# Issuing the loads from ScalarE's queue instead of SyncE's in a two-layer graph attention kernel

### What is the reference?

```python
h = jnp.maximum(_layernorm(x), 0.0)                     # x: 64 graphs x 128 rows x 384, f32
x = x + L0(h, adj)                                      # 12 heads of 32
h = jnp.maximum(_layernorm(x), 0.0)
x = x + L1(h, adj, adj)
# L0: q, k, v = h @ W + b; scores = q k^T / sqrt(32) + beta * adj, -9e15 where adj <= 0
#     softmax over keys, @ v
# L1: q, k = h @ W.T; v = h @ Wv.T + bv; scores = q k^T / sqrt(384) + 2 * adj
#     rows of scores that are all zero give zero; softmax, @ v, @ Wo.T + bo
```

### Which lines change?

The functions that load rows, residual and adjacency are also written for ScalarE. In each step from step 0 on, ScalarE now issues the load of rows for g + 8, the adjacency once in four steps, and the residual for g - 6, with the same waits as before, ahead of all its other work of that step. SyncE keeps the loads ahead of the first step, the weights, the stores and the transposes. No transfer changes in size, number or source.

```diff
@@ block.sync, step
-                if layer_of(n, g + LOAD) is not None:
-                    load_x(s, n, g + LOAD)
-                if g == 0 and 1 <= n < BOTH - 1:
-                    load_adj(s, n, 1)
-                if layer_of(n, g - LOW) is not None:
-                    load_residual(s, n, g - LOW)
                 if layer_of(n, g - STORE) is not None:
                     store(s, n, g - STORE)
@@ block.scalar
+            def load_x(s, n, k):
+                q, r = divmod(k, BG)
+                layer = layer_of(n, k)
+                at = (s.nth(k, 1, -GRAPHS * layer))
+                freed = (s.nth(k - 2 * BG + 1))
+                if layer == 1:
+                    stored = (s.nth(k - r - GRAPHS, DMA // RING, DMA))
+                if some(freed):
+
+                    act.wait_ge(s_h, freed)
+                    act.nop(nofuse=True)
+                if layer == 1:
+
+                    act.wait_ge(s_store[r], stored)
+                    act.nop(nofuse=True)
+                act.dma_start(xin[:, s.parity(q), r, :], rows_in[layer][at]).then_inc(s_x[BG * s.parity(q) + r], DMA)
+
+            def load_residual(s, n, k):
+
+                layer = layer_of(n, k)
+                at = (s.nth(k, 1, -GRAPHS * layer))
+                before = layer_of(n, k - RING)
+                if before is not None:
+                    added = (s.nth(k - RING + 1, 1, -GRAPHS * before))
+                    act.wait_ge(s_out if before else s_sum, added)
+                    act.nop(nofuse=True)
+                act.dma_start(xres[:, k % RING, :], rows_in[layer][at]).then_inc(s_xres[k % RING], DMA)
+
+            def load_adj(s, n, ahead):
...
@@ block.scalar, step
                 exps = layer_of(n, g - EXP) is not None
+                if n >= 0 and layer_of(n, g + LOAD) is not None:
+                    load_x(s, n, g + LOAD)
+                if g == 0 and 1 <= n < BOTH - 1:
+                    load_adj(s, n, 1)
+                if layer_of(n, g - LOW) is not None:
+                    load_residual(s, n, g - LOW)
                 if layer_of(n, 0) == 1 and projects:
                     values_high(s, n, g)
                 if layer_of(n, g + SPLIT) is not None:
                     rows_high(s, g + SPLIT)
```

More of the change, by code:

```diff
@@ L255, in load_x @@
                 sp.dma_start(xin[:, s.parity(q), r, :], rows_in[layer][at]).then_inc(s_x[BG * s.parity(q) + r], DMA)
[L257 to L266, removed]
             def load_adj(s, n, ahead):
@@ L477, in _ @@
         def _(act):
+            def load_x(s, n, k):
[22 more added lines that the diff above has]
+            def load_adj(s, n, ahead):
+                layer = layer_of(n + ahead, 0)
+                at = (s.nth(BG * ahead, 1, -GRAPHS * layer))
+                before = layer_of(n + ahead - 2, 0)
+                if before is not None:
+                    freed = (s.nth(BG * (ahead - 1), 1, -GRAPHS * before))
+                    act.wait_ge(s_bias1 if before else s_bias0, freed)
+                    act.nop(nofuse=True)
+                act.dma_start(adj_in[:, s.parity(ahead), :, :],
+                             adj[bass.ds(at, BG)].rearrange("g n m -> n g m")) \
+                    .then_inc(s_adj[s.parity(ahead)], DMA)
             def weight_high(n):
```

### Where does the old version spend its time?

The page is one execution under the profiler, slowest core; times in us unless marked ns, Lnnn a source line. Parts: engine busy times, 40 slices in busy tenths (PEclk is TensorE's granted clock), DMA queues, the critical chain, the costliest instruction groups (busy, mean ns, idle before and its releaser), DMA issues.

```text
span 1090.7 us, 39294 instructions
## 1 busy us (share of the span) xinstructions
PE 997.2 (91%) x14016; PEld 658.5 (60%) x14016; DVE 891.6 (82%) x4498; ACT 879.2 (81%) x1865; POOL 790.0 (72%) x905
## 2 busy tenths in 40 slices
PE   1789999999999999998999999989999999999956
PEld 0446666666666665665666666666666666666643
DVE  4689899899999998987788788877888878877762
ACT  3479899999999998988788788777887878877761
POOL 1048999999999998988776667665766757676671
PEclk9999999999999999999899999999999999999986
DMA  7139999999999999998878778886879787898894
GB/s 250 37 67 199 208 205 215 214 211 215 216 215 210 209 218 214 178 209 174 193 159 159 157 170 173 149 181 141 173 162 180 156 181 159 162 164 136 156 160 96
DMA packets 477971, 191.85 MB, mean 176 GB/s; under 512 B 409168, under 2 KB 477776, under 8 KB 477776
## 3 DMA queue, kind: packets, MB, share of 16 engines
q1 hardware_dynamic: 477776, 189.33, 86.7%
HBM read 63.44 MB, written 25.17 MB: 81 GB/s over the span
## 4 chain that ended last, share of the span: by engine, by line
PE 38%; DMA 7%; POOL 6%; DVE 4%; issue 2%; ACT 2%; SPq 1%; DVEq 0%; POOLq 0%; ACTq 0%
PE ps_qk L825 16%; PE ps_v L825 10%; DMA probsT<-probs 7%; PE ps_o L891 4%; PE ps_turn L816 4%; PE ps_s L874 3%; POOL probs L411 3%; POOL rstd L379 1%; DVE attnT L715 1%; PE ps_qk L822 1%; ACT attnT L559 1%; PE ps_v L822 1%; DVE stats L610 1%; DVE scores L665 1%; DVE y L724 0%
## 5 line engine op out<-in xcount | busy, mean ns | idle before, releaser
L665 DVE CUSTOM_DVE_ANT_0 scores<-ps_s,bias 128x128 f32<-128x128 f32 x1536 | 342.5, 286 | 0.4 <-issue 0.2
L825 PE MATMUL ps_qk<-hT,w 128*128 128x512 f16 x1152 | 270.1, 380 | 0.0
L532 ACT ACTIVATE scores<-scores,log_top 128x128 f32<-128x128 f32 x768 | 237.2, 392 | 1.6 <-POOL log_top L405 1.4
L398 POOL TENSOR_TENSOR scores<-scores,top 128x768 f32<-128x768 f32 x128 | 188.3, 1471 | 43.4 <-DVE top L665 43.4
L417 POOL TENSOR_TENSOR probs<-scores,probs 128x768 f16<-128x768 f32 x128 | 210.7, 1646 | 12.1 <-ACT probs L547 5.1
L825 PE MATMUL ps_v<-w,hT 128*128 128x384 f16 x1152 | 214.2, 333 | 0.0
L411 POOL TENSOR_TENSOR probs<-scores,probs 128x768 f16<-128x768 f32 x128 | 211.1, 1649 | 3.2
L825 PEld LDWEIGHTS ps_qk<-hT,w 128*128 128x128 f16 x1152 | 113.0, 98 | 123.0 <-issue 1.3
L891 PE MATMUL ps_o<-vals,probsT 128*128 128x33 f16 x4608 | 137.9, 178 | 33.3 <-DMA probsT<-probs 32.8
L825 PEld LDWEIGHTS ps_v<-w,hT 128*128 128x128 f16 x1152 | 115.0, 100 | 72.2 <-issue 6.5
L891 PEld LDWEIGHTS ps_o<-vals,probsT 128*128 128x128 f16 x4608 | 128.7, 96 | 49.6 <-DMA probsT<-probs 45.1
(11 more groups left out here) (60 smaller groups left out, 1447.1 us busy)
## 6 DMA issues: line engine op xcount, KB each, us to landing
xin<-in_x_dram SPq DMA_DIRECT2D x64, 192.0 KB, 3.3
xres<-in_x_dram SPq DMA_DIRECT2D x64, 192.0 KB, 3.2
x<-y SPq DMA_DIRECT2D x64, 192.0 KB, 4.1
xin<-x SPq DMA_DIRECT2D x64, 192.0 KB, 3.2
xres<-x SPq DMA_DIRECT2D x64, 192.0 KB, 3.5
out_dram<-y SPq DMA_DIRECT2D x64, 192.0 KB, 3.5
adj_in<-in_adj_dram SPq DMA_DIRECT2D x32, 256.0 KB, 3.3
probsT<-probs SPq DMA_TRANSPOSE x256, 4.3
```

What stands on the lines that cost most here:

```text
L398: nc.gpsimd.tensor_tensor(t, t, top[:, k % RING, 0:SHIFTED].unsqueeze(2).to_broadcast([P, SHIFTED, P]), ALU.subtract).then_inc(s_shift, 1)
L532: ins = nc.scalar.activation(t, t, ACT.Exp, bias=log_top[:, k % RING, j:j + 1])
L665: ins = nc.vector.tensor_tensor_reduce(scores[:, k % RING, h, :], ps_s[j][:, P * u:P * (u + 1)], bias[:, s.parity(q), r, :], SCALES[layer_ ...
L825: ins = nc.tensor.matmul(dst, stationary(a, t), moving(b, t), start=(row is None and t == 0 and n == 0), stop=(t == KT - 1 and n == 2))
```

### How long did it take before?

| what | value |
|---|---|
| median of 3 runs | 1092.83 us |
| the profiled execution | 1092.49 us, its span 1090.7 us |
| TensorE matmuls busy | 997.2 us, 91% of the span |
| VectorE busy | 891.6 us, 82% |
| ScalarE busy | 879.2 us, 81%, 1865 instructions |
| GpSimd busy | 790.0 us, 72% |
| DMA queue of SyncE | 189.33 MB, 86.7% of the 16 DMA engines' span |
| rows or residual, issue to landing | 3.2 to 3.5 us, 192 KB each |
| transpose of probabilities, issue to landing | 4.3 us, 256 of them |

### What happened to the run time?

The edit cost 2.2% of the run time.

The kernel takes 1120.11 us (four runs, 1107.65 to 1124.1) against 1093.85 us before: a ratio of 1.0218, 95% interval 1.016 to 1.0277. It is slower. The profiled execution of the changed kernel took 1124.01 us.

What follows compares the result with a forecast made beforehand. The prediction took the first layer to be bound by several engines at once: TensorE, VectorE and ScalarE. It summed 1093 + 19 + 4 - 8 = 1108 us, range 1076 to 1136.

Steps and rivals of the forecast that it cites:

- Term 1: First layer: if ScalarE stands still during issues, each step needs 0.44 us more, 28 us over 64 steps, less a third: 19 us.
- Term 2: Second layer: ScalarE's slack, about 1.7 us of an 8.5 us step, hides most of the issues; 4 us are lost.
- Term 3: SyncE, rid of 1.0 us of issues ahead of the low transposes, gives back 8 us of TensorE's 32.8 us wait.
- The strongest way to the other side: ScalarE's issues cost nothing under running activations and half the transposed-probability wait disappears: 1077 us; faster by over 0.3%: 0.31.

### Why the prediction had the direction right and the reason wrong

The prediction was 1108 us, in a range of 1076 to 1136 us, slower with a chance of 0.57. The measured 1120 us lie in the range and on the forecast side. The rise is 26 us where 15 were forecast, and the sum that gave it didn't hold: its largest term, 19 us of idle time on ScalarE, has its counterpart in 25.4 us of the trace, but by luck, since these arise otherwise, and taking them away gained nothing.

**What the chip did.** The loads of rows and residual carry the loss: with them alone on ScalarE's queue the kernel took 1118.09 us, with the adjacency alone 1097.35 us, against 1093 us before. Their data is needed for it: with seven eighths of the bytes of these loads left out, and every issue and packet still there, the kernel took 1083.32 us with the loads on ScalarE and 1083.26 us with them on SyncE. So is their moment: with the same loads on the same queue issued later in ScalarE's step, the kernel took 1101.88 us. In the kernel before, SyncE issued the loads behind a pair of transposes of the probabilities, on the same queue; ScalarE issues them about 5.6 us earlier, just ahead of a transpose, on a queue of its own. In the first layer, where the DMA engines are busy 94 to 96% of the time, the packets of both then share these engines, and the transposes take a median 5.5 us from issue to landing instead of 4.5 (4.5 again with the loads issued later).

By which wait this costs the time is not the same in all slow kernels. In the changed kernel itself the waits for transposed probabilities in the first layer did not grow (TensorE 11.7 us after 16.7, ScalarE 4.0 after 4.0 us), as the transposes of the high probabilities also left 1.2 us earlier in the step; there ScalarE idled 25.4 us at the issues and TensorE waited 17.3 us instead of 0.8 for the values. With the adjacency back on SyncE the first was gone, and the waits for transposed probabilities rose to 30.6 and 17.9 us, at the same time within the noise. What joins the two is the early data of the loads; the step from there to the changed kernel's own waits is argued and not shown.

**Term 1, ScalarE stands still while it issues: 19 us.** This step failed. The term was two issues and a quarter in every step, 1.0 us less 0.56 us of slack, with nothing for the waits, on the condition that an issue occupies ScalarE as it occupies SyncE's queue. In most steps it does not: in one step both issues, at 413.47 and 413.89 us, start while the first of the two copies ahead of them still runs (the copies start at 413.28 and 414.02 us and take 0.83 us each), and ScalarE's next copies follow without a gap. The issues were even shorter than I had put them for the rows, 0.33 us against 0.54. It was mostly in the steps with an adjacency that ScalarE lost time, 25.4 us in all over 19 steps, behind a wait for VectorE's bias and a residual's issue drawn out to as much as 2.49 us. I had put the waits at nothing, and that was wrong; but with the adjacency moved away this idle time fell to 2.7 us and the kernel stayed at 1118 us, because waits for the transposes took its place. The slack was worked out with a step of 7.3 us; in the kernel before the steps of the first layer take 6.9 us in the mean (the 10th of ScalarE's last copies starts at 134.2 us, the 59th at 472.29 us), which moves this term by only about 1 us. Where issues stand behind a short copy they do hold ScalarE: with the loads put later it idled 66.0 us at that point.

**Term 2, the second layer: 4 us.** It was not settled. The busy times of 650 to 850 us are nearly unchanged. In the profiled run some 12 us more were lost behind the first layer, part of it at a granted clock of 0.90. With the adjacency one step later on ScalarE's queue it was 15 us, at the granted clock of the kernel before (0.978); with the adjacency back on SyncE the profiled run lost none there.

**Term 3, SyncE gives back 8 us.** It failed as well. TensorE's wait for transposed probabilities went from 32.8 to 35.3 us: 5 us less in the first layer, and more behind it. SyncE was freed of the issues and the transpose of the high probabilities left 1.0 instead of 2.2 us after the start of ScalarE's last copy, but it landed 6.7 instead of 6.6 us after it: what was won at the issue was lost on the way. SyncE's other issues also grew: the store into the second layer's rows took 0.55 us instead of 0.38; it is now the first plain DMA behind a pair of transposes; before, that was the load of rows with its 0.54 us.

**The strongest way to the other side** was that the issues cost ScalarE nothing and TensorE waits less, for 1077 us. Its first half came true in most steps, its second didn't. What the sum left out is the third thing that the change moves, beside the two engines' issue time: the moment at which 384 KB a step enter DMA engines that are already full. The row of the busy times had the share of 0.96 in its last columns, and the timeline had the moments of the loads and of the transposes; I used neither for this.

The Trainium skill, in "DMA: Bandwidth & Descriptors", section "Issuing engines are not separate DMA queues", states that DMAs started by different engines run on the same 16 DMA engines and interleave, and that spreading them saves only the time of the issue. The trace agrees: the change saved SyncE the issues, and the packets ran side by side (24% of the transposes' packets began during one of the rows, instead of 9%). Here the kernel did not only gain nothing, it took 2% longer.

**What stays open.** By which wait the early data cost the changed kernel its time, as said above. Then, whether the early moment would cost as much on one queue. Of two kernels made to show it, one brought the rows late (93.7 us of waits on VectorE, 1108.57 us) and the other started the transposes late (1168.29 us). Both kept the transposes' time from issue to landing at 4.2 to 4.4 us, so the longer way was seen only with a queue of its own and the early moment together; but the second of them, too, lost 15 us in the first layer, where the changed kernel lost 20, so a queue of its own isn't shown to be needed for the loss. Why it lost 65 us more in the second layer wasn't looked into beyond the later start of the transposes. The last 0.6% of the kernel with late loads is put down to ScalarE's 66 us at the issues by argument only. And short loads also lift the load off the DMA engines as a whole, so the pair shows that the loss needs the bytes, but neither how much each load contributes nor whether the sharing with the transposes or the full engines alone bring it about.

### What carries over to other kernels?

Before a DMA is given to another engine's queue, look up when it would leave there and what else is in flight at that moment; where the DMA engines are near full and a short chain waits for other transfers, a load with time to spare is worth trying behind those transfers, in their queue or at a later place of the other engine's program; here the later place took the loss from 2.0 to 0.6%. A DMA issued behind two long instructions of ScalarE hid behind them, one with a semaphore to wait for did not. If a wait goes away by an experiment and the time stays, look for the wait that has taken its place before the cause is named.

### What I had not expected of the hardware

ScalarE's queue runs ahead of the engine: with two copies of 0.83 us ahead of it, an issue began 0.55 us before the second of them started. An issue on ScalarE's queue took 0.33 us for the rows, quite steadily (0.33 to 0.39), but the residual's right behind it or behind the adjacency's 0.40 to 2.49 us, and the long ones fell mostly into the time in which SyncE was issuing transposes. One core's transposes of 12 blocks of 128 x 128 in float16 landed a median 4.0 us after their issue beside short loads, 4.5 us in the kernel before and 5.5 us beside loads from the other queue, at nearly the same 24 to 27 ns for each packet. The packets of the rows, 1536 bytes each, did get slower, from a mean of 79 ns to 89 to 100 ns in the four kernels whose loads leave early from a queue of their own.
